# The second tile's split, turn and pair sums moved into slot 0 of a recommendation tower

## The edit

`split_lo(1)` moves from after slot 0's product 11 to after its product 7, and `sum_x1(1)` from there to after product 11. `turn(1)` moves from behind slot 0 to between its contractions 7 and 8. The first pair sum of slot 2 is made between contractions 10 and 11, in the misc banks (`b` is None), the second behind slot 0 in ring 0, and the third in the misc banks again. `sums_at_once` is gone; its calls stand in the loop. The instructions are as many as before, with the same shapes.

```diff
--- before.py
+++ after.py
@@ -238,7 +238,8 @@
                 act.wait_ge(sums_ready, 3 * p + c + 1)
                 if c == 0 and p > 0:
                     act.wait_ge(x1_ready, p)
-                nc.scalar.activation(squares[:, c, :], ring[b][0:ONE].rearrange("p k c -> p (k c)"), ACT.Square)\
+                sums = (pair if b is None else ring[b])[0:ONE]
+                nc.scalar.activation(squares[:, c, :], sums.rearrange("p k c -> p (k c)"), ACT.Square)\
                     .then_inc(squared, 1)
 
             def copy_x1(p):
@@ -381,12 +382,6 @@
                 if q % 2 == 0 and q >= 6 and q // 2 + 2 < TILES:
                     split_hi(q // 2 + 2)
 
-            def sums_at_once(p, b):
-
-                for c in range(3):
-                    square(p, c, b)
-                copy_x1(p)
-
             act.wait_ge(pairs_turned, 1)
             act.wait_ge(pads_zeroed, 5)
             for c in range(3):
@@ -406,7 +401,10 @@
                 slot(q)
                 if q == 0:
                     copy_turned(1)
-                    sums_at_once(2, 0)
+                    square(2, 0, None)
+                    square(2, 1, 0)
+                    square(2, 2, None)
+                    copy_x1(2)
             copy_x2(LAST)
             copy_x2t(LAST)
             copy_sum1(NB - 1)
@@ -450,10 +448,10 @@
                         split_lo(t)
                     if s == 7 and t is not None and t <= 4:
                         split_lo(t)
-                    if s == 7 and q + 1 < SLOTS:
+                    if s == 7 and q == 0:
+                        split_lo(1)
+                    if s == (7 if q > 0 else 11) and q + 1 < SLOTS:
                         sum_x1(q + 1)
-                    if s == 11 and q == 0:
-                        split_lo(1)
 
             nc.vector.memset(parts[:, :, 2 * F:64].bitcast(F32), 0.0).then_inc(pads_zeroed, 1)
             nc.vector.memset(mix[:, :, :], 0.0).then_inc(pads_zeroed, 1)
@@ -523,9 +521,10 @@
 
             def add_pairs(p, c, b):
 
+                sums = pair if b is None else ring[b]
                 for k in range(2):
                     rows = slice(64 * k, 64 * k + TURNED)
-                    m = nc.tensor.matmul(ring[b][0:ONE, k, :], pair_sums[rows, c, :], x0p[rows, p // 2 % 2, p % 2, :], start=True, stop=True)
+                    m = nc.tensor.matmul(sums[0:ONE, k, :], pair_sums[rows, c, :], x0p[rows, p // 2 % 2, p % 2, :], start=True, stop=True)
                 m.then_inc(sums_ready, 1)
 
             def layer1(p, c):
@@ -669,6 +668,9 @@
                     pe.wait_ge(diag_done, q + 1)
                     gram_of(q - 1, 0)
                 contract(q, 7)
+                if q == 0:
+                    pe.wait_ge(diag_done, 1)
+                    turn(1)
                 if plain and t is not None:
                     layer1(p, 1)
                 if late:
@@ -700,6 +702,9 @@
                     pe.wait_ge(multiplied, products_of(n + 2))
                     add_pairs(p, 2 if plain else 1, n % 2)
                 contract(q, 10)
+                if q == 0:
+                    pe.wait_ge(turn_copied, 2)
+                    add_pairs(2, 0, None)
                 if t is None:
                     if plain:
                         layer1(p, 1)
@@ -726,16 +731,6 @@
                 contract(q, 11)
                 if late:
                     layer1(p, 2)
-
-            def sums_at_once(p, b):
-
-                pe.wait_ge(turn_copied, p // 2 + 1)
-                add_pairs(p, 0, b)
-                for c in range(1, 3):
-                    pe.wait_ge(squared, 3 * p + c)
-                    add_pairs(p, c, b)
-                    layer1(p, c - 1)
-                layer1(p, 2)
 
             pe.wait_ge(picks_done, 1)
             for c in range(3):
@@ -771,10 +766,12 @@
             for q in range(SLOTS):
                 slot(q)
                 if q == 0:
-                    pe.wait_ge(diag_done, 1)
-                    turn(1)
                     pe.wait_ge(multiplied, products_of(2))
-                    sums_at_once(2, 0)
+                    add_pairs(2, 1, 0)
+                    layer1(2, 0)
+                    add_pairs(2, 2, None)
+                    layer1(2, 1)
+                    layer1(2, 2)
             pe.wait_ge(gram_copied, 2 * LAST)
             turn_x2(LAST)
             pe.wait_ge(x2t_copied, SLOTS)
```

## The computation

```python
e = jnp.stack([tbl_f[ids[:, f]] for f in range(24)], axis=1)     # 2048 x 24 x 16
# X0 = e, Xk = e; three times, with W0, W1, W2 (64 outputs each):
Wr = W.reshape(24, Xk.shape[1], 64)
Xk = jnp.einsum('bfd,bhd,fho->bod', X0, Xk, Wr)
outs.append(Xk.sum(axis=2))
# the three sums side by side, 2048 x 192, then with dense_ctx (2048 x 16):
h = jnp.maximum(concatenate([z, dense_ctx], axis=1) @ W_top1 + b_top1, 0.0)
h = jnp.maximum(h @ W_top2 + b_top2, 0.0)
y = h @ W_top3
```

## Where the time went without the edit

| | |
|---|---|
| time, median of 3 | 755.39 us |
| profiled execution, its own time / its span | 755.11 us / 753.3 us |
| TensorE busy | 693.0 us (92%) |
| VectorE busy | 494.7 us (66%) |
| ScalarE busy | 380.1 us (50%) |
| GpSimd busy (gathers) | 363.3 us (48%) |
| tile 1's high part copied (`split_hi(1)`) | 67.30 us, 0.86 us long |
| tile 1's low part (`split_lo(1)`) | 74.97 us, 0.79 us long |
| copy of slot 2's x1 | 88.96 us, 0.60 us long |

### One profiled run, no edit

One profiled execution on the slowest core, in us unless ns is written; L12 is line 12 of the kernel. 1 busy time (PEld: TensorE's weight loads), 2 busy tenths in 40 slices (PEclk: granted clock), 3 DMA queues, 4 the chain that ended last, 5 costly groups with the idle time before them and its releaser, 6 DMA issues.

```text
span 753.3 us, 11038 instructions
## 1 busy us (share of the span) xinstructions
PE 693.0 (92%) x4273; PEld 294.6 (39%) x4273; DVE 494.7 (66%) x468; ACT 380.1 (50%) x726; POOL 363.3 (48%) x388
## 2 busy tenths in 40 slices
PE   1368798989999999999999999999999999999987
PEld 0112233444434444444444444444444344343442
DVE  4017386876888568487888568477888557477930
ACT  1041455465555565446565655547564655545432
POOL 6777777767777472725665472715665000000000
PEclk9987899999999999999999999999999999999999
DMA  6038264656666536355665536256655545245500
GB/s 127 7 56 181 29 129 92 124 108 120 119 120 119 117 53 120 67 115 117 119 117 118 117 68 121 53 114 117 118 118 118 112 78 115 41 104 114 111 2 0
DMA packets 56578, 73.30 MB, mean 97 GB/s; under 512 B 16742, under 2 KB 23534, under 8 KB 56510
## 3 DMA queue, kind: packets, MB, share of 16 engines
q1 hardware_dynamic: 44237, 69.42, 46.1%
q0 software_dynamic: 12288, 3.17, 4.0%
HBM read 5.43 MB, written 0.01 MB: 7 GB/s over the span
## 4 chain that ended last, share of the span: by engine, by line
PE 86%; DVE 4%; ACT 3%; POOL 3%; issue 2%; SPq 1%; DMA 1%; ACTq 0%; DVEq 0%
PE acc L545 43%; PE acc L535 11%; PE misc L568 6%; PE ring L521 5%; PE ring L595 4%; PE ring L528 3%; DVE prod L437 3%; PE misc L577 3%; POOL emb L204 3%; PE misc L560 2%; PE ring L586 2%; PE misc L512 2%; PE ring L587 2%; PE misc L552 1%; SPq L186 1%
## 5 line engine op out<-in xcount | busy, mean ns | idle before, releaser
L437 DVE TENSOR_TENSOR prod<-ring,x1w 128x1024 f32<-128x1024 f32 x384 | 443.3, 1217 | 168.4 <-PE ring L521 158.3
L204 POOL DMA_INDIRECT emb<-in_table,idx x384 | 363.1, 946 | 214.7 <-issue 113.7
L545 PE MATMUL acc<-prod,w 128*64 128x512 f32 x1536 | 374.7, 606 | 6.8 <-DVE prod L437 4.6
L241 ACT ACTIVATE squares<-ring 120x1024 f32<-120x1024 f32 x96 | 98.2, 1025 | 131.8 <-PE ring L528 131.8
L545 PEld LDWEIGHTS acc<-prod,w 128*64 128x64 f32 x1536 | 95.7, 136 | 174.7 <-issue 129.8
L535 PE MATMUL acc<-squares,w 120*64 120x512 f32 x384 | 102.0, 620 | 1.2 <-ACT squares L241 1.2
L273 ACT ACTIVATE diag<-misc,own_row 128x192 f32<-128x192 f32 x256 | 83.2, 455 | 8.9 <-PE misc L552 8.9
L285 ACT ACTIVATE gram<-misc 128x416 f32<-128x416 f32 x64 | 57.8, 905 | 55.9 <-PE misc L568 54.3
L568 PEld LDWEIGHTS misc<-diag,x2t 128*64 128x64 f32 x1024 | 53.1, 135 | 36.6 <-issue 35.6
L568 PE MATMUL misc<-diag,x2t 128*64 128x104 f32 x1024 | 57.5, 253 | 0.7 <-ACT x2t L265 0.7
L232 ACT ACTIVATE x0p<-misc 48x256 fp32r<-48x256 f32 x128 | 48.4, 378 | 16.9 <-PE misc L512 15.6
(11 more groups left out here) (55 smaller groups left out, 280.5 us busy)
## 6 DMA issues: line engine op xcount, KB each, us to landing
x1w<-x SPq DMA_DIRECT2D x256, 256.0 KB, 5.3
emb<-in_table,idx POOLq DMA_INDIRECT x384, 2.4
wt<-in_wt SPq DMA_DIRECT2D x1, 512.0 KB, 5.3
w<-in_w SPq DMA_DIRECT2D x1, 384.0 KB, 4.5
w<-in_w SPq DMA_DIRECT2D x2, 192.0 KB, 5.1
wt1a<-in_wt SPq DMA_DIRECT2D x1, 256.0 KB, 5.1
idx<-in_ids SPq DMA_DIRECT2D x1, 180.0 KB, 3.3
wt1b<-in_wt SPq DMA_DIRECT2D x1, 128.0 KB, 4.2
```

The lines of the kernel that those rows point to most:

```text
L204: nc.gpsimd.indirect_dma_start(out=emb[:, t % 2, f, :], out_offset=None, in_=x["tables"][f], in_offset=bass.IndirectOffsetOnAxis(ap=idx[:, ...
L241: nc.scalar.activation(squares[:, c, :], ring[b][0:ONE].rearrange("p k c -> p (k c)"), ACT.Square)\
L437: nc.vector.tensor_tensor(prod[:, (STEPS * q + s) % NZ, :], ring[n % 2].rearrange("p k c -> p (k c)"), x1w[:, q % 2, h, :], ALU.mult).then ...
L545: m = nc.tensor.matmul(acc[q % 2][H * k:H * k + H, :], w1[:, h * FGS + f, :], z[:, k * BLK:(k + 1) * BLK], start=s == 0, stop=s == STEPS - 1)
```

## On the chip

Run time went down by 0.97%.

The changed kernel takes 748.02 us, the median of 4 runs (746.99 to 748.6), against 755.38 us for the kernel before in the same set: a ratio of 0.9903, 95% interval 0.9886 to 0.992, or 7.4 us less.

What follows compares the result with a forecast made beforehand. One serial chain between slot 0's last product and slot 1 was taken as the bound. Contraction 11's end near 77.4 us plus the remaining steps put slot 1 at 82.1 instead of 89.61, 7.5 us sooner: 748.0 us, 746.6 to 750.2.

Steps and rivals of the forecast that it cites:

- the clock: Between slot 0 and slot 1: its 0.75 in the old stretch is part of the gain; if it still falls, 1 to 2 us are given back.
- the hidden copies: In slot 0: copies of the turned tile run from 72.7 to 75.8 us under contractions 8 to 10, ending 3.28 us of idle TensorE.
- the alternating banks: Slot 2's pair sums: alternating banks hides the first two squares of 1.02 us under TensorE's work.
- the step on which the sign hung: Behind slot 1: TensorE is busy 19.00 of 19.00 us at clock 1.00, so slack does not absorb the gain.
- The way to a slower kernel: In slot 0: the turn stalls contractions 8 to 11, the clock falls, the gain is waited away: 756 us; chance of slower 0.02.
- the forecast times: Slot 0 to slot 1: turn near 71.6, copies 72.7 to 75.8, contraction 11 ending near 77.4, slot 1 about 82.1 us.
- the sum: Behind contraction 11: 0.5, 1.0, 0.5, 0.9, 0.2, 1.0 and 0.6 us remain, giving slot 1 at about 82.1 us.

## Afterwards

### Why the prediction was right

The prediction was 748.0 us; measured were 748.02. The mechanism held; that the two agree to 0.02 us is luck, as the four runs lie between 746.99 and 748.6 us.

**The main cause.** Slot 1 contracts 7.43 us sooner (82.18 instead of 89.61 us), because TensorE no longer stands idle for 3.28 us behind slot 0 while ScalarE copies the turned tile, and because the clock therefore doesn't fall to its 1.2 GHz level for the pair sums and layer-1 products that follow. From contraction 6 of slot 0 to slot 1 it was 19.92 us before and is 12.44 now. The 7.48 us divide so:

- 2.50 us are the clock. With TensorE given useless matmuls during the wait and nothing moved, the trace showed the stretch from the turn to slot 1 at clock 1.00 and 10.98 us long instead of 13.48. All of it lies behind the first pair sums (6.60 us to slot 1 instead of 9.10), and with the turn early and all sums in ring 0 that part was 6.60 us too. With the next wait, of 1.11 us, filled too, the kernel took 753.1 us against 755.69 (ratio 0.996, interval 0.9946 to 0.9974).
- 3.76 us are the hidden copies: with the turn early but all three pair sums in ring 0 the distance was 13.66 us, 6.26 less than before, of which the clock has 2.50. Of the 3.76, 3.28 are the wait itself. Most of the rest fits the contractions 6 to 9, which took 4.22 us before, with waits for products in them, and now take two times 1.94 with the turn in between. That part was not tried by itself, and the same contractions took from 3.67 to 4.53 us in the other traces with the turn late. The kernel with the turn early and ring 0 alone took 749.48 us.
- 1.22 us are the alternating banks together with the first pair sum's place before contraction 11. Alone, with the turn still late, the banks gave 0.9 us in the trace and nothing measurable in the time (754.94 against 755.41 us). How the 1.22 divide between banks and place was not tried.

**Nothing behind slot 1 took it back.** This was the step on which the sign hung: the prediction held that what slot 1 gains is not absorbed later. It read this from TensorE busy for 19.00 of the 19.00 us after the stretch; the changed kernel shows the same 19.00, and the last copy of the output comes 7.41 us sooner (742.17 instead of 749.58 us). GpSimd's idle time fell from 214.7 to 207.4 us, which shows that the gathers had room.

**The turn inside slot 0 stalled nothing.** The way to a slower kernel was that the lower part would hold the turn, and the turn the contractions. The lower part ended at 70.82 us, contraction 7 at about 71.6, and the turn began at 71.61; the forecast times of the turn (71.6), the copies (72.7 to 75.8), the end of contraction 11 (77.4) and slot 1 (82.1) were all met within 0.1 us. The distances could be, because each operation's duration had been measured at full clock and the order was known from the code. That the times themselves fit is luck: they start from contraction 6, which stood at 69.69 us before and at 69.74 after, but between 68.41 and 71.91 in the other traced runs.

**Two sizes beside the sum were off.** The prediction said that 1 to 2 us would be given back if the clock still fell; it is 2.5, since at the low level four layer-1 products take 1.98 instead of 1.08 us and two pair-sum matmuls 0.78 instead of 0.49, with eight more products and two more pair-sum matmuls behind them in the same chain. And the alternating banks were said to hide the first two squares of 1.02 us each. With the turn early and ring 0 alone only the first square makes TensorE wait (1.12 us); the second ran from 77.61 to 78.63 us, nearly all under layer-1 products that TensorE did from 77.50 to 78.58. Neither touched the total, which was summed forward from full-clock durations.

The Trainium skill, page "TensorE: Matmul & The Clock Gate", section "What's actually happening", says of TensorE that "the default state is throttled, and activity releases the throttle", with two levels. The traces agree: the clock was 1.00 up to 81.70 us and 0.50 from 81.80, after TensorE had worked for 0.49 us since 77.22; it came back to 1.00 at 88.60 us with TensorE busy from 82.11 on, and it was 1.00 throughout when useless matmuls filled the first wait. The same skill's page "PSUM — Partial Sum Buffer", section "Summary: rules for kernel authors", advises another bank for a matmul while PSUM is read. The changed kernel does this: the pair sums start in ring 0 at 77.36 us, while ScalarE reads the misc banks until 77.48.

### What to carry to other kernels

Where one engine copies what another must have next, put the producing step so early that the copy runs under work that is independent of it; here the operands could be ready at 70.8 us, and the step stood at 76.1. Price the gap with what the clock does afterwards: the copies' 3.28 us of waiting cost another 2.5 us in the matmuls behind them. A change of buffers is read from the wait that it removes: together with an earlier first sum it took away one wait of 1.12 us and was worth 1.22 in the traces; with the larger gap still there, it was worth 0.9 in the trace, and the time showed nothing.

### What was not expected of the hardware

Filling TensorE's waits with matmuls whose output nobody reads shortened a chain to which they contribute nothing, by 2.5 us. Once down, the clock stayed at 0.50 for some 6.4 us in which TensorE had no pause (82.11 to 88.5). One gap of 3.28 us could be enough: with the banks alternated and the turn late the clock was down when it ended; in the kernel before it fell 1.2 us later, in the next wait. Filling the gap of 3.28 us alone left runs from 752.6 to 758.0 us with mean clocks from 0.991 down to 0.978; filling the gap of 1.11 us behind it as well gave 751.9 to 753.4 us and 0.987 to 0.990. One traced run at full clock did not show that the other runs of the same kernel had it too. What the clock did in the slower of them is not known from a trace.
